# A transformer block on eight cores: the last head's output projections reordered, a tile split in two, and idle products in three of TensorE's waits

**Profiler page.** How to read it: one execution, slowest core, us unless ns; L and a number is a source line. 1 busy time by engine, 2 the same in 40 slices (tenths; PEclk the granted TensorE clock), 3 DMA queues, 4 the chain that set the end, 5 groups by cost and what they waited for, 6 DMA issues and landing times.

```text
span 364.2 us, 5504 instructions; the slowest of 8 cores (360.1 to 364.2 us)
## 1 busy us (share of the span) xinstructions
PE 351.4 (96%) x2112; PEld 311.5 (86%) x2112; DVE 264.3 (73%) x563; ACT 158.3 (43%) x332; POOL 93.5 (26%) x83
## 2 busy tenths in 40 slices
PE   7899999999999999999999999999999998989993
PEld 7878889888989898989898988898899877958872
DVE  5875495979674859564888698868885856678874
ACT  1475563437254624462356236533644244123320
POOL 3362840233024212412241224032404011011001
PEclk9999999999999999999999999999999998789998
DMA  7993292131383111202211211130113027000001
GB/s 193 329 325 113 90 326 79 58 88 30 99 336 88 29 58 59 84 10 82 58 44 46 86 49 44 53 88 1 31 58 88 0 70 278 1 2 0 0 2 58
DMA packets 9098, 32.14 MB, mean 88 GB/s; under 512 B 1136, under 2 KB 1264, under 8 KB 8304
## 3 DMA queue, kind: packets, MB, share of 16 engines
q1 hardware_dynamic: 9072, 31.79, 27.8%
HBM read 31.26 MB, written 0.52 MB: 87 GB/s over the span
## 4 chain that ended last, share of the span: by engine, by line
PE 87%; DVE 7%; DMA 1%; ACT 1%; POOL 1%; issue 1%; SPq 0%; POOLq 0%; DVEq 0%
PE score L1043 12%; PE accum L1043 12%; PE accum L1073 11%; PE score L1095 8%; PE accum L1055 6%; PE tp L1155 6%; PE score L1293 4%; PE tp L1113 4%; PE accum L1205 3%; PE tp L1156 3%; PE tp L1205 3%; PE accum L1319 2%; PE accum L1135 2%; PE score L1135 2%; PE accum L1180 1%; DMA ternary_f<-x 1%
## 5 line engine op out<-in xcount | busy, mean ns | idle before, releaser
L555 POOL TENSOR_TENSOR w_kqo<-raw_kqo,w_kqo 128x512 fp32r<-128x512 f32 x16 | 20.7, 1292 | 131.2 <-ACT w_kqo L632 131.2
L691 ACT ACTIVATE probs<-score,small 128x512 f32<-128x512 f32 x48 | 32.8, 686 | 49.6 <-DVE small L886 34.5
L1073 PE MATMUL accum<-w_v,tokens 128*128 128x256 f32 x384 | 50.7, 286 | 0.0
L1043 PE MATMUL score<-tokens,w_kqo 128*128 128x512 f32 x192 | 48.0, 398 | 0.0
L1073 PEld LDWEIGHTS accum<-w_v,tokens 128*128 128x128 f32 x384 | 47.3, 191 | 0.2 <-issue 0.2
L1043 PE MATMUL accum<-tokens,w_kqo 128*128 128x512 f32 x192 | 46.3, 390 | 0.0
L1043 PEld LDWEIGHTS accum<-tokens,w_kqo 128*128 128x128 f32 x192 | 36.0, 188 | 7.6 <-DVE w_kqo L772 0.2
L1043 PEld LDWEIGHTS score<-tokens,w_kqo 128*128 128x128 f32 x192 | 34.9, 188 | 6.8
L545 POOL TENSOR_TENSOR w_kqo<-raw_kqo,w_kqo 128x1024 fp32r<-128x1024 f32 x14 | 33.6, 2399 | 13.9 <-ACT w_kqo L628 13.9
L1095 PE MATMUL score<-keys,qt 128*128 128x512 f32 x144 | 35.9, 392 | 0.3 <-DVE qt L784 0.2
L1155 PE MATMUL tp<-by_rows 128*128 128x512 f32 (+1 forms) x116 | 32.6, 346 | 0.0
(11 more groups left out here) (158 smaller groups left out, 710.8 us busy)
## 6 DMA issues: line engine op xcount, KB each, us to landing
raw_kqo<-wkqo SPq DMA_DIRECT2D x14, 512.0 KB, 3.6
ternary_f<-w SPq DMA_DIRECT2D x2, 2816.0 KB, 10.5
raw_kqo<-wkqo SPq DMA_DIRECT2D x18, 256.0 KB, 2.7
raw_v<-wv SPq DMA_DIRECT2D x7, 512.0 KB, 3.5
ternary_f<-x SPq DMA_DIRECT2D x8, 256.0 KB, 6.4
ternary_f<-w SPq DMA_DIRECT2D x1, 1536.0 KB, 7.9
tokens_f<-w SPq DMA_DIRECT2D x1, 1536.0 KB, 7.3
ternary_f<-w SPq DMA_DIRECT2D x1, 1280.0 KB, 7.9
```

The source lines that it names most:

```text
L555: nc.gpsimd.tensor_tensor(w_kqo[:, n % 2, 1, 2 * D:3 * D], raw_kqo[:, 2 * D:3 * D], f32(w_kqo[:, n % 2, 0, 2 * D:3 * D]), ALU.subtract).th ...
L691: nc.scalar.activation(probs[:, PLACES[n]:PLACES[n] + HALF], score[n][:, :], ACT.Exp, bias=negmax[:, t:t + 1], scale=1.0 if n == 1 else -1 ...
L1043: ins = nc.tensor.matmul(bank(op)[:, :], w_kqo[:, head % 2, a, c * E:(c + 1) * E], xnt[:, b, c, half_of(half)], start=(c == 0 and n == 0), ...
L1073: ins = nc.tensor.matmul(bank(op)[:, k * 2 * E:(k + 1) * 2 * E], xnt[:, a, c, q_tile(2 * part + k)], w_v[:, pair % 2, b, c * 2 * E:(c + 1) ...
```

**Old kernel.**

| what | value |
|---|---|
| time, median of 3 runs | 366.15 us (366.12 to 366.26) |
| the profiled execution | 366.05 us, of which the slowest core's span 364.2 us |
| spans of cores 0 to 7, us | 361.5, 361.3, 362.1, 364.2, 360.1, 364.1, 361.5, 360.2 |
| mean granted TensorE clock of cores 0 to 7 | 0.993, 0.993, 0.988, 0.983, 0.995, 0.983, 0.992, 0.996 |
| busy share on core 3: TensorE, VectorE, ScalarE, GpSimd | 96%, 73%, 43%, 26% |
| head 13's last projections begin, core 3 | 286.65 us |
| last head's scores begin, core 3 | 298.98 us |
| first product of the FFN, core 3 | 324.70 us |

**Computes.**

```python
def attention(x):                                  # x: (2, 1024, 512)
    q, k, v = (einsum('bsd,hed->bhse', x, W) for W in (W_Q, W_K, W_V))
    scores = einsum('bhse,bhme->bhsm', q, k) / sqrt(128)
    pattern = softmax(where(causal, -1e9, scores))
    z = einsum('bhsm,bhme->bhse', pattern, v)
    return einsum('bhse,hde->bsd', z, W_O)         # sum over the 16 heads
def ffn(x):                                        # hidden width 1365, ternary w1, w3, w2
    return einsum('bsh,dh->bsd', silu(x @ w1q.T) * (x @ w3q.T), w2q)
x = x + layernorm(attention(layernorm(x)))
x = x + layernorm(ffn(layernorm(x)))
```

**Modification.** Head 12's two projections go from the end of head 13 to the front of the last head, ahead of its scores; head 13's two go behind the scores, with their evictions ahead of the sum P that packs the probabilities. The banks of these projections change, and with them the evictions for which the last head's transposes wait; `rinv` keeps four heads. The split of head 14's output weights (`o`, h = 15) moves from head 14 to the last head. At the end of head 13 the projection W comes ahead of the second half of V. A new step B, three and two products of the identity with itself into a spare bank, stands behind the transposes and ahead of x1's transposes; three more stand ahead of the last chunk of W. VectorE's statistics of x1's first tile step behind the last split of Y, and its normalisation between the two splits of W. That tile is normalised, transposed and split in two halves, and the FFN's first products wait for each half and part by itself. In the FFN the transposes g 5 come ahead of the products down 2.

```diff
+def in_turn(h, values, weighed):
...
+    return [values, weighed] if h < LAST - 2 else [weighed, values]
...
 def steps(h):
...
     if h == LAST:
-        return [("O", h - 2, 0), s[0], s[1], ("O", h - 2, 1), ("Z", h - 1, 0), ("Z", h - 1, 1), t[0], t[1], t[2],
-                ("Z", h, 1), ("Z", h, 0), ("O", h - 1, 0), ("Y", h // 2, 0), ("O", h, 0),
-                *[("Y", h // 2, c) for c in range(1, C)], ("W", h - 1, 1), ("W", h, 1), ("O", h - 1, 1), ("X", h, 0),
+        return [("O", h - 3, 0), ("O", h - 3, 1), s[0], s[1], ("O", h - 2, 0), ("O", h - 2, 1), ("Z", h - 1, 0), ("Z", h - 1, 1), t[0], t[1], t[2],
+                ("B", 3, 0), ("Z", h, 1), ("Z", h, 0), ("O", h - 1, 0), ("Y", h // 2, 0), ("O", h, 0),
+                *[("Y", h // 2, c) for c in range(1, C)], ("W", h - 1, 1), ("W", h, 1), ("O", h - 1, 1), ("B", 2, 1), ("X", h, 0),
                 ("O", h, 1)]
...
     y = [("Y", pair, c) for c in range(C)]
-    return ahead + [y[0], y[1], *mean, ("Z", h, 0), y[2], y[3], ("half V", pair + 1, 1), ("W", h - 1, 0), ("V", pair + 1, 1),
-                           ("W", h, 0), ("O", h - 1, 0), ("O", h - 1, 1)] + ([("O", h, 0), ("O", h, 1)] if h < LAST - 2 else [])
+    return ahead + [y[0], y[1], *mean, ("Z", h, 0), y[2], y[3], ("half V", pair + 1, 1), ("W", h - 1, 0),
+                    *in_turn(h, ("V", pair + 1, 1), ("W", h, 0))] + ([("O", n, t) for n in (h - 1, h) for t in range(QT)] if h < LAST - 2 else [])
...
     if h == LAST:
-        return [("O", h - 2, 0), *s, ("O", h - 2, 1), ("Z", h - 1, 0), t[0], t[1], t[2], ("O", h - 1, 0),
-                ("Z", h, 0), y[0], ("O", h, 0), y[1], y[2], ("x1", h, 0), y[3], ("x1n", h, 0), ("W", h - 1, 1), ("W", h, 1),
+        return [("O", h - 3, 0), ("O", h - 3, 1), *s[:3], ("O", h - 2, 0), ("O", h - 2, 1), s[3], ("Z", h - 1, 0), t[0], t[1], t[2], ("O", h - 1, 0),
+                ("Z", h, 0), y[0], ("O", h, 0), y[1], y[2], ("x1", h, 0), y[3], ("x1s", h, 0), ("W", h - 1, 1), ("x1n", h, 0), ("W", h, 1),
                 ("O", h - 1, 1), ("X", h, 0), ("O", h, 1)]
...
     mean = [("M", 0, 0)] if h == MEANS else []
-    return order + [y[0], *mean, *y[1:], ("W", h - 1, 0), ("V", h // 2 + 1, 1), ("W", h, 0), ("O", h - 1, 0), ("O", h - 1, 1)
-                           ] + ([("O", h, 0)] if h < LAST - 2 else [])
+    return order + [y[0], *mean, *y[1:], ("W", h - 1, 0), *in_turn(h, ("V", h // 2 + 1, 1), ("W", h, 0))] + (
+        [("O", h - 1, 0), ("O", h - 1, 1), ("O", h, 0)] if h < LAST - 2 else [])
...
     if h == LAST:
-        return [*s, ("Z", h - 1, 0), t[0], t[1], t[2], ("o", h + 1, 0), ("Z", h, 0), *y, ("W", h - 1, 1), ("W", h, 1),
+        return [s[0], ("o", h, 0), s[1], ("Z", h - 1, 0), t[0], t[1], t[2], ("o", h + 1, 0), ("Z", h, 0), *y, ("W", h - 1, 1), ("W", h, 1),
                 ("X", h, 0)]
     if h == HEADS - 2:
-        return [s[0], ("o", h + 1, 0), s[1], ("K", h + 1, 0), t[0], ("K", h + 1, 1), t[1], t[2], ("Q", h + 1, 0)]
+        return [*s, ("K", h + 1, 0), t[0], ("K", h + 1, 1), t[1], t[2], ("Q", h + 1, 0)]
     order = [*s, t[0], ("K", h + 1, 0), ("o", h + 1, 0), t[1], ("Q", h + 1, 0), t[2]]
...
         return order + ([("nat", 0, n) for n in range(HK)] if h == 0 else []) + [("V", h // 2 + 1, 0)]
-    order += [*y, ("W", h - 1, 0), ("V", h // 2 + 1, 1), ("W", h, 0)]
+    order += [*y, ("W", h - 1, 0), *in_turn(h, ("V", h // 2 + 1, 1), ("W", h, 0))]
     return order + ([("v", (h + 3) // 2, 0)] if (h + 3) // 2 < PAIRS else [])
...
+HELD = [op for op in PE_ORDER if op[0] == "O" and op[1] >= LAST - 3 and op not in (
+    ("O", LAST - 3, 0), ("O", LAST - 2, 0), ("O", LAST, 1))]
...
 RING = [op for op in PE_ORDER if op[0] in ("Q", "V") or op[0] == "K" and op[2] == 0 and op[1]
...
 FFN_STEPS = (("up", 0), ("up", 1), ("x", 1), ("up", 2), ("up", 3), ("g", 0), ("g", 1), ("up", 4), ("g", 2), ("up", 5),
-             ("g", 3), ("down", 0), ("down", 1), ("g", 4), ("down", 2), ("g", 5), ("down", 3), ("down", 4), ("down", 5))
+             ("g", 3), ("down", 0), ("down", 1), ("g", 4), ("g", 5), ("down", 2), ("down", 3), ("down", 4), ("down", 5))
...
         power, negpart, negmax = few(1), few(1), few(QT)
-        rowsum, rowsum1, rinv = few(3), few(1), few(2 * QT)
+        rowsum, rowsum1, rinv = few(3), few(1), few(4 * QT)
         x_stats, x_mv = few(6 * KT), few(2 * KT)
...
                 return (tp[1], score[1], score[2], score[0])[part] if n == PAIRS - 1 else tp[part % 2]
-            if n < HEADS - 2 and op not in (("O", LAST - 2, 0), ("O", LAST - 2, 1)):
+            if kind == "O" and n >= LAST - 3:
+                return {(LAST - 3, 0): tp[0], (LAST - 2, 0): tp[1], (LAST, 1): tp[1]}.get((n, part), accum[2])
+            if n < HEADS - 2:
                 if kind == "O":
...
                 return accum[2] if n % 2 == 0 else score[1]
-            if kind == "O":
-                return tp[1] if part and n != LAST - 1 else accum[2]
             if part == 0:
...
             return y[:, :, 0, :], y[:, :, 1, :], sums[:, 0], sums[:, 1]
...
+        def by_chunk(bank_of, chunks):
+            return bank_of[:, 0:(chunks.stop - chunks.start) * P].rearrange("p (c q) -> p c q", q=P)
...
+        def x1_parts(t):
...
+            if t == 0:
+                return (slice(0, 2), tp[0], 1), (slice(2, C), score[2], 2)
+            return (slice(0, C), tp[1], 3),
...
             def x1_hi(t):
-                act.wait_ge(s_x1t, t + 1)
-                nc.scalar.activation(x1nt[:, 0, :, q_tile(t)], tp[t][:, :].rearrange("p (c q) -> p c q", c=C), ACT.Copy
-                                     ).then_inc(s_x1hi, 1)
+                for chunks, bank_of, n in x1_parts(t):
+                    act.wait_ge(s_x1t, n)
+                    nc.scalar.activation(x1nt[:, 0, chunks, q_tile(t)], by_chunk(bank_of, chunks), ACT.Copy
+                                         ).then_inc(s_x1hi, 1)
...
                                                ALU.mult, ALU.add).then_inc(s_x1_sum, 1)
...
+            def x1_statistics(t):
                 dve.wait_ge(s_x1_sum, t + 1)
...
                 dve.wait_ge(s_lrstd[1], t + 1)
-                nc.vector.tensor_scalar(x1n[:, t, :], x1_shifted[:, t, :], l_mv[:, 2 * n:2 * n + 1], l_rstd[:, n:n + 1],
-                                        ALU.subtract, ALU.mult).then_inc(s_x1n, 1)
+                for chunks, _, _ in x1_parts(t):
+                    cols = slice(chunks.start * P, chunks.stop * P)
+                    nc.vector.tensor_scalar(x1n[:, t, cols], x1_shifted[:, t, cols], l_mv[:, 2 * n:2 * n + 1],
+                                            l_rstd[:, n:n + 1], ALU.subtract, ALU.mult).then_inc(s_x1n, 1)
...
             def x1_lo(t):
-                dve.wait_ge(s_x1hi, t + 1)
-                nc.vector.tensor_tensor(x1nt[:, 1, :, q_tile(t)], tp[t][:, :].rearrange("p (c q) -> p c q", c=C),
-                                        f32(x1nt[:, 0, :, q_tile(t)]), ALU.subtract).then_inc(s_x1lo, 1)
+                for chunks, bank_of, n in x1_parts(t):
+                    dve.wait_ge(s_x1hi, n)
+                    nc.vector.tensor_tensor(x1nt[:, 1, chunks, q_tile(t)], by_chunk(bank_of, chunks),
+                                            f32(x1nt[:, 0, chunks, q_tile(t)]), ALU.subtract).then_inc(s_x1lo, 1)
...
                     elif op[0] == "T":
-                        n, r = 3 * h + op[2], QT * (h % 2)
+                        n, r = 3 * h + op[2], QT * (h % 4)
                         dve.wait_ge(s_t_hi, n + 1)
...
                         x1_of(0)
+                    elif op[0] == "x1s":
+                        x1_statistics(0)
                     elif op[0] == "x1n":
...
                     elif op[0] == "O":
-                        t, r = op[2], QT * (op[1] % 2) + op[2]
+                        t, r = op[2], QT * (op[1] % 4) + op[2]
                         dve.wait_ge(s_acc, full(op))
...
             x1_of(1)
+            x1_statistics(1)
             x1_norm(1)
...
+            def keep_busy(count, place=accum[0][:, 0:P]):
+                for _ in range(count):
+                    nc.tensor.matmul(place, identity[:, :], identity[:, :], start=True, stop=True)
...
+            spare = accum[2][:, 0:P], score[1][:, 0:P]
...
             def x_transpose(n):
...
-                if part < 2 and h and h % 2 == 0:
+                if part < 2 and 0 < h < LAST - 1 and h % 2 == 0:
...
                     pe.wait_ge(s_acc_free, done(("O", h - 2, part)))
-                elif h == LAST and part == 1:
-                    pe.wait_ge(s_acc_free, done(("O", h - 2, 1)))
+                elif h == LAST and part < 2:
+                    pe.wait_ge(s_acc_free, done(("O", LAST - 3 + part, 0)))
                 if part == 0:
...
                 for c in range(C):
+                    if c == C - 1:
+                        keep_busy(3, tp[1][:, 0:P])
                     pe.wait_ge(s_y_free, C * (PAIRS - 1) + c + 1)
...
                     take_turn(op)
-                elif op == ("O", LAST - 2, 0):
```

(46 more changed lines are left out.)

**Estimate beforehand.** TensorE's hand-overs with VectorE and its clock bound the last head. Core 3 without falls 360.5, less 0.5, 0.5 and 0.3, ends at 359.2; run time 1.85 over span gives 361.0, plus 0.4: 361.4 us, range 360.2 to 363.6.

**Outcome.** The kernel now needs 1.7% less time.

The changed kernel takes 360.22 us (median, 360.03 to 360.56) against 366.20 us of the kernel before on the same chip: a ratio of 0.9833, with an interval of 0.9816 to 0.985. The spans of the eight cores lie between 357.6 and 358.2 us; before they lay between 360.1 and 364.2. Three executions, of the kernel before and of two of the experiments, took 381 to 402 us with cores of one die at a lower mean granted clock (0.84 to 0.98) than the other's; they are left out of all times here.

The account below looks back on a forecast made before the run.

Parts of the forecast that it names:

- The clock: Last head: falls to 0.50 cost core 3 about 4 us; filling the waits mostly ends them.
- the lag of 0.4 us: Core 3 against core 4 before the fall: added to core 4's end for core 3's end near 360.5 without falls.
- the long fall: Last head, after TensorE's 0.89 us wait for VectorE to free a transpose bank; forecast to go on every core.
- the short one: Last head, clock fall after 1.26 us of waiting for the last weighed tokens; may stay on one of eight cores.
- The long fall from 306 us on: Slower end: products fail to hold the clock, some 3 us of work doubles; 367.5 us, slower given 0.03.
- The moved projections: Head 12's two, 1.44 us, leave head 13's end for the last queries' wait; head 13's two fill the softmax's wait.
- from the earlier transposes: Last head: second transposes no longer tied to a late eviction; 0.5 us estimated.
- VectorE's order and the halves: x1's statistics (0.71 + 0.18 us) step behind the last tokens, due again before normalisation; halves give part back; 0.5 us.
- The FFN: Head transposes of 0.33 us leave the end of the chain; 0.3 us estimated.
- The allowance: 0.4 us added to the run's time because a short second fall may stay on one of eight cores.

**Why the prediction was right in its direction and too small in its gain.**

The forecast was 361.4 us, in a range of 360.2 to 363.6. The kernel took 360.22 against 366.20 in the same runs; that ratio, 0.9833, makes 360.0 of the 366.15 from which the forecast started, just under the range. By the ratio the gain was 6.1 us, where 4.8 were forecast. Distances below count from the first matmul of head 13's values, a mark that all cores share; the profiled execution of each kernel gives them.

**The main cause.** Two things made the kernel faster. First, TensorE's clock no longer falls to its lower level in the last head. Before, two of the eight cores lost 3.6 us there against a core without a fall (3.65 the slowest), and the slowest core sets the time. The kernel before, with nine products of nothing (matmuls of the identity with itself) put into the waits of the last head and no work moved, took 0.992 of its time, 363.3 us, and showed 1.00 on every core: about 2.9 of the 6.1 us are to be had by the clock alone. Second, the new order of the work brings even a core without falls 2.56 us sooner to the FFN, 36.90 us after head 13's values instead of 39.46.

**The clock: right, with one reason less sure than it was put.** The prediction read from the windows that the slowest core ran at 0.50 from 309 to 312 us while another ran the same stretch at 1.00, put the cost at about 4 us, and held that the filled waits would end it. The levels are those that the Trainium skill states in "TensorE: Matmul & The Clock Gate", "What's actually happening": half of the full clock or all of it. The trace agrees: 0.50 and 1.00, and other figures only in windows in which it changed. Without falls the slowest core was to end near 360.5. Its own start with the times of the core without a fall gives 281.59 + 39.46 + 39.50 = 360.55; the lag of 0.4 us in the prediction's working was 0.61, and a shorter FFN on that core made up for it. But the prediction gave the products of nothing a part that the long fall did not need. With all moves of the change and no products, waits of 0.92 and 0.55 us are there again and no core of eight shows the long fall; the short one came on one core and cost it 0.78 us up to the FFN. Either measure ends the long fall by itself. In the change both act, and no run says which was first. The long fall from 306 us on, which the prediction feared as its slower end, came on no core.

**The moved projections: the failed step.** The prediction named the 1.44 us of head 12's projections that leave the end of head 13, but in the sum it put only 0.5 us, "from the earlier transposes", for all that comes ahead of the projection W of the weighed tokens. Measured it is 1.38 us at the first chunk of W (31.24 against 32.62 after head 13's values). With only head 12's two projections put back the FFN began 1.11 us later and TensorE waited 0.93 us for the last queries again. That wait stood in the chain of waits before the change, as two pieces of ScalarE and VectorE ahead of the last scores (core 3):

```profile
298.10 0.40 ACT qt L644
298.52 0.43 DVE qt L784
```

Before, one projection of head 13 of 0.70 us lay in it and 0.23 us stayed idle; the change puts that one behind the scores and 1.39 us of head 12 in its place. The last scores begin 1.06 us sooner (16.33 after head 13's values instead of 17.39), and from them to the last head's weighed values it takes 7.26 us instead of 7.30. So the earlier transposes, which the prediction followed, brought almost nothing up to there, and with head 13's projections only about 0.25 us at the first chunk of W.

**VectorE's order and the halves: mis-sized.** The prediction put 0.5 us for both, since the statistics come due again ahead of x1's normalisation. With the statistics back ahead of the last split of the weighed tokens the last chunk of W began 0.9 us later and the FFN still 0.74 later: little was given back. VectorE then stood idle 0.84 us for ScalarE ahead of the next split, where in the change it waits 0.36 us for GpSimd ahead of the normalisation. With x1's tile in one piece the FFN began 0.3 us later. Together 1.1 us. The parts measured this way (1.11, 0.25, 0.74 and 0.3) add up to 2.4 of the 2.56 us.

**The FFN: in keeping with the forecast, not tested alone.** 0.3 us were forecast from the transposes that leave the end of the chain. From its first product to the end the FFN took 39.36 us in the mean of the eight cores, and 39.69 in the kernel before with products of nothing, which has no falls either. No run moved these transposes alone.

**The allowance: open.** The prediction added 0.4 us for a short fall that might stay on one core. None of the eight cores of the profiled execution (360.03 us) shows one. In two of the other three executions, 360.56 and 360.41 us, one core reads a mean granted clock of 0.993 and 0.992 and ends at 358.7 and 358.4 us; whether that is a short fall no trace shows.

**What to carry to other kernels.**

Where cores with the same program end apart, count the steps of the slowest and of the quickest from a common instruction: here that splits 3.65 us of clock from 2.56 us of order, and the windows of the granted clock tell which of the two a stretch has. A few matmuls of nothing in a wait that they do not lengthen (here nine, worth 2.9 us) are a cheap first trial against a falling clock; but look also for real work of an earlier stage to put there, since that wins its own time besides. When work moves into a wait, price the smaller of the work and the wait at the place where the work lands, even if another wait further on looks like the one that matters.

**What the runs showed of the hardware that was not expected.**

The fall of the clock does not follow from the length of the waits alone. Before the change all eight cores waited alike in the last head (each came to the weighed values of the last head 24.69 to 24.72 us after head 13's values), and two fell at that place while six did not; four of the six fell later on, at the wait of 1.45 us for the last weighed tokens, and two not at all. In the changed kernel without its products of nothing one of eight fell at that later place, after the same waits as the others. What decides it among equal cores no run here shows.

A VectorE instruction of 128x1 took 1.21 us before the change and 0.15 after. The timelines, first of core 3 before, then of core 0 after:

```profile
307.20 1.27 POOL L555 TENSOR_TENSOR w_kqo<-raw_kqo,w_kqo 128x512 fp32r<-128x512 f32 x1 [14.53 <-ACT w_kqo L632]
307.27 1.21 DVE L910 TENSOR_TENSOR small<-small 128x1 f32<-128x1 f32 x1
```

```profile
306.29 0.15 DVE L933 TENSOR_TENSOR small<-small 128x1 f32<-128x1 f32 x1
...
307.06 1.28 POOL L572 TENSOR_TENSOR w_kqo<-raw_kqo,w_kqo 128x512 fp32r<-128x512 f32 x1 [4.33 <-ACT w_kqo L649]
```

Before, it began 0.07 us after GpSimd's split of the output weights and ended with it; after, it came ahead of the split. So it was on all eight cores of both (1.20 to 1.22 us, and 0.15). In the change with x1's statistics put back, three cores began it 0.07 to 0.10 us behind the split and took 1.20 to 1.23 us, the other five ahead of it and took 0.15. On one core of the change without products both began within 0.01 us of each other, and it took 0.15. The Trainium skill, "SBUF — State Buffer", "SBUF: two separate sides", says that a VectorE instruction with two inputs in SBUF and a GpSimd instruction that reads SBUF share a pair of ports, and that the one that starts later is blocked for the whole of the other. The trace agrees: the later one ended with the other, 1.21 us instead of 0.15. It cost no end time here: it does not stand in the chain of waits of the slowest core of either kernel.
